# Value transposes of each cross-attention step placed ahead of the third output projection

### What does this kernel compute?

```python
def _L0_xattn_ref(query, key, value, position_ids, src_mask, Wq, Wk, Wv, Wo):
    q = (query @ Wq).reshape(nb, q_len, H, D).transpose(0, 2, 1, 3)     # H 32, D 128
    k = (key @ Wk).reshape(nb, q_len, KVH, D).transpose(0, 2, 1, 3)     # KVH 8
    v = (value @ Wv).reshape(nb, q_len, KVH, D).transpose(0, 2, 1, 3)
    q = q * cos + _rotate_half(q) * sin
    k = k * cos + _rotate_half(k) * sin
    k, v = jnp.repeat(k, GROUPS, axis=1), jnp.repeat(v, GROUPS, axis=1)
    scores = jnp.einsum('bhqd,bhkd->bhqk', q, k) / jnp.sqrt(jnp.float32(D))
    attn = jax.nn.softmax(jnp.where(mask == 0, -1e9, scores), axis=-1)
    x = jnp.einsum('bhqk,bhkd->bhqd', attn, v)
    return x.transpose(0, 2, 1, 3).reshape(nb, q_len, H * D) @ Wo

x = x + _L0_attn_ref(_layernorm(x, axis=-1), ...)
x = x + _L0_xattn_ref(_layernorm(x, axis=-1), ctx_4096, ctx_4096, pos_BxS2, mask_BxSxS2_ik0, ...)
x = x + _L0_ffn_ref(_layernorm(x, axis=-1), ...)
```

### Which lines change?

In every step but the first, the four value transposes of `turn_values2` come ahead of the third output projection of the step before, and no longer between the third and the fourth. No instruction is added or removed.

```diff
                     attend2(i - 1, 2)
                     attend2(i - 1, 3)
                     projected(1)
-                    projected(2)
                 if first:
                     project_out1(NT - 1)
                     pe.wait_ge(ln_lo, 2 * NT - 1)
                 turn_values2(i)
                 if not first:
+                    projected(2)
                     projected(3)
                 scores2(i, first)
```

### Where does the old version spend its time?

One profiled execution on the slowest core, in us unless ns is written; L12 is line 12 of the kernel. 1 busy time (PEld: TensorE's weight loads), 2 busy tenths in 40 slices (PEclk: granted clock), 3 DMA queues, 4 the chain that ended last, 5 costly groups with the idle time before them and its releaser, 6 DMA issues.

```text
span 809.7 us, 14039 instructions
## 1 busy us (share of the span) xinstructions
PE 725.3 (90%) x5024; PEld 586.5 (72%) x5024; DVE 582.4 (72%) x920; ACT 363.2 (45%) x934; POOL 536.0 (66%) x491
## 2 busy tenths in 40 slices
PE   5768998679599999999999999999999999999584
PEld 4658896567477777878777787877778778777451
DVE  5685668875486867668686766868676686868887
ACT  4587787663243434344343534433353443334332
POOL 3675767876586659558675955867595586756246
PEclk9898999989799999999999999999999999999796
DMA  8000000013042010201101020120102010000002
GB/s 319 2 1 2 1 2 14 26 66 117 6 138 71 10 53 0 78 0 52 66 12 52 0 78 0 52 68 10 52 0 78 0 52 13 0 26 1 1 24 81
DMA packets 9518, 32.80 MB, mean 41 GB/s; under 512 B 1296, under 2 KB 1424, under 8 KB 7056
## 3 DMA queue, kind: packets, MB, share of 16 engines
q1 hardware_dynamic: 9104, 31.37, 11.1%
q0 software_dynamic: 384, 1.05, 0.5%
HBM read 30.32 MB, written 2.10 MB: 40 GB/s over the span
## 4 chain that ended last, share of the span: by engine, by line
PE 55%; DVE 20%; POOL 11%; issue 8%; ACT 4%; DMA 2%; SPq 0%; POOLq 0%; DVEq 0%; ACTq 0%
PE bank L356 14%; PE bank L358 13%; PE bank L357 13%; PE bank L549 6%; POOL rot_sb L1093 3%; DVE o2l_sb L1324 2%; PE both L578 2%; DVE xn_sb L1216 2%; POOL xn_sb L965 2%; POOL q2l_sb L965 2%; DVE rot_sb L1314 1%; PE bank L471 1%; POOL rest_sb L965 1%; PE both L356 1%; PE both L358 1%
## 5 line engine op out<-in xcount | busy, mean ns | idle before, releaser
L356 PE MATMUL bank<-xTh_sb,wqh_sb 128*128 128x512 f32 (+1 forms) x320 | 123.0, 384 | 0.9 <-DVE xn_sb L1307 0.6
L357 PE MATMUL bank<-xTl_sb,wqh_sb 128*128 128x512 f32 (+1 forms) x320 | 119.6, 374 | 0.0
L358 PE MATMUL bank<-xTh_sb,wql_sb 128*128 128x512 f32 (+1 forms) x320 | 119.5, 374 | 0.0
L356 PE MATMUL bank<-woh_sb,o2h_sb 128*128 128x512 f32 x256 | 106.5, 416 | 13.7 <-DVE o2l_sb L1324 13.7
L357 PE MATMUL bank<-wol_sb,o2h_sb 128*128 128x512 f32 x256 | 101.9, 398 | 0.0
L358 PE MATMUL bank<-woh_sb,o2l_sb 128*128 128x512 f32 x256 | 101.8, 398 | 0.0
L1302 DVE TENSOR_TENSOR rot_sb<-bank,cos_sb 128x512 f32<-128x512 f32 x80 | 55.3, 692 | 54.5 <-PE bank L358 23.0
L1330 DVE TENSOR_TENSOR x_sb<-x_sb,bank 128x512 f32<-128x512 f32 x64 | 43.9, 687 | 57.4 <-PE bank L358 56.9
L1116 POOL TENSOR_TENSOR s_sb<-s_sb,rs_sb 128x512 f32<-128x512 f32 x30 | 30.7, 1044 | 73.7 <-DVE rs_sb L1433 73.7
L356 PEld LDWEIGHTS bank<-woh_sb,o2h_sb 128*128 128x128 f32 x256 | 48.6, 190 | 32.3 <-issue 16.6
L356 PEld LDWEIGHTS bank<-xTh_sb,wqh_sb 128*128 128x128 f32 x320 | 60.6, 189 | 14.7 <-issue 1.0
(11 more groups left out here) (221 smaller groups left out, 2358.8 us busy)
## 6 DMA issues: line engine op xcount, KB each, us to landing
wq_raw_sb<-wq SPq DMA_DIRECT2D x9, 1024.0 KB, 7.0
wo_raw_sb<-wo SPq DMA_DIRECT2D x8, 1024.0 KB, 4.7
wv_raw_sb<-wv SPq DMA_DIRECT2D x9, 256.0 KB, 2.7
wk_raw_sb<-wk SPq DMA_DIRECT2D x9, 256.0 KB, 3.0
x_sb<-x SPq DMA_DIRECT2D x8, 256.0 KB, 7.8
wq_raw_sb<-ctxT SPq DMA_DIRECT2D x2, 1024.0 KB, 5.0
out<-x_sb SPq DMA_DIRECT2D x8, 256.0 KB, 2.0
s_sb<-mask SPq DMA_DIRECT2D x4, 128.0 KB, 4.5
```

The source lines that it names most:

```text
L356: nc.tensor.matmul(o, lhs[0], rhs[0], start=first, stop=False)
L357: nc.tensor.matmul(o, lhs[0], rhs[1], start=False, stop=False)
L358: return nc.tensor.matmul(o, lhs[1], rhs[0], start=False, stop=last)
```

### How long did it take before?

| what | before |
|---|---|
| time, median of 3 runs | 811.16 us (808.81 to 811.17) |
| the profiled execution's own time | 811.49 us |
| its span | 809.7 us |
| TensorE busy | 725.3 us (90%) |
| VectorE, GpSimd, ScalarE busy | 582.4, 536.0, 363.2 us |
| mean granted TensorE clock | 0.962 |
| TensorE idle before L356 for `o2l_sb` | 13.7 us, 16 times |

### What was expected?

The prediction took TensorE to bound the cross-attention steps. Seven even steps at 0.44 us each gave 3.1 us, and 811.2 - 3.1 = 808.1 us, faster by 0.38%, with a range of 805.8 to 810.8 us.

### Did it help?

The edit saved 0.53% of the run time.

| what | before | after |
|---|---|---|
| time, median of 6 runs | 810.82 us (808.5 to 811.6) | 805.71 us (805.34 to 806.92) |
| the profiled execution's own time | 811.49 us | 806.65 us |
| its span | 809.7 us | 804.8 us |
| TensorE busy | 725.3 us | 724.0 us |
| TensorE idle before L356 for `o2l_sb` | 13.7 us, 16 times | 10.0 us, 16 times |

The ratio is 0.9947 with a 95% interval of 0.993 to 0.9963: 4.3 us faster, between 3.0 and 5.7. The last three rows of the table cut the span in three. The 15 changed steps lie in the middle one, and it is 3.4 us shorter.

What follows compares the result with a forecast made beforehand.

Steps and rivals of the forecast that it cites:

- TensorE sets the pace of these steps: Cross-attention steps: TensorE is busy nearly without a break, its only idle times being short waits for VectorE's `o2l_sb`.
- the gain can only be a filled wait: Ahead of the third output projection: no work changes, so only the 0.44 us of transposes filling a 0.79 us wait counts.
- an even step gains 0.44 us: Even steps: transposes end inside the 0.79 us wait before the third projection, so the scores begin 0.44 us earlier.
- the other engines shift with TensorE: Head of the next step: VectorE, ScalarE and GpSimd wait for TensorE's results, so they should shift with it.
- the odd steps have no wait at the third projection: Odd steps: `o2l_sb` ends at 391.91, before TensorE arrives at 392.24; transposes trade places with 2.8 us of projection, winning nothing.
- 7 steps gain: Even steps past the first number 7, each gaining 0.44 us, for a sum of 3.1 us.
- a denser stream may cost clock: Over some 540 us of steps, losing 0.01 of clock costs 5.6 us, giving 813.7 us; slower by over 0.3%: chance 0.04.
- The mean of 0.962 in the forecast: TensorE's mean granted clock, from which the forecast considered a loss of 0.01 over the steps.

### Why was the prediction right, and where it was short?

The main cause: four value transposes that stood behind a waiting matmul now run during its wait. TensorE waited 0.79 us for VectorE's `o2l_sb` ahead of the third output projection in each even step, and waits 0.32 us now; each even step is 0.46 us shorter (35.49 to 35.03 us). With the transposes moved in the even steps alone, the kernel took 807.16 us against 810.34. With them done twice over in that place, it took 806.44 us, and an odd and an even step together took 70.30 us, as with the four transposes alone (70.29; 70.77 before): the place itself was free.

- That TensorE sets the pace of these steps and that the gain can only be a filled wait: right. Moved in the odd steps alone, the same transposes gave 810.13 us against 810.34, a ratio of 1.0002.
- That an even step gains 0.44 us: right, 0.46 in the trace. It is the transposes' own time up to the next matmul (430.90 - 430.55 = 0.35 us) and the slower start of the stream behind them: the first two matmuls after transposes start 0.32 us apart, where others start 0.23 apart. Behind a wait the stream has that slow start anyway (0.33), so it is now paid once and not twice. In the trace of before:

```profile
430.90 0.48 PE L356 MATMUL bank<-woh_sb,o2h_sb 128*128 128x512 f32 x1
431.22 0.40 PE L357 MATMUL bank<-wol_sb,o2h_sb 128*128 128x512 f32 x1
```

- That the other engines shift with TensorE: right. The scores' last operand, `q2l_sb`, is still 2.2 us early, and from 285 to 740 us TensorE waited for nothing but `o2l_sb`, before (9.6 us, 13 times) and after (6.5 us, 13 times).
- That the odd steps have no wait at the third projection and that 7 steps gain: this was the step that fell short. It was read from one odd step of the loop. There the first output projection waits 0.69 us for the first half of `o2l_sb`, and behind that wait TensorE comes to the third projection after the second half is done. The last step is odd too, but GpSimd splits no weights in it, the first half is there 1.03 us sooner, and the wait, 0.74 us, stands ahead of the third projection. The last step gained 0.47 us (35.32 to 34.85) with the whole change and 0.46 with the transposes moved in the odd steps alone. Eight steps gain, not seven, so the sum would have been 3.5 us and not 3.1. In the trace the eight gained 3.7 us and the odd steps of the loop lost 0.28, 0.15 of it in step 1, which leaves 3.4 between the first scores of step 0 and those of step 15. That the loss comes from the change is not shown.
- That a denser stream may cost clock: it did not. TensorE was granted 1.00 of its clock from 230 to 740 us before and after. The mean of 0.962 in the forecast comes from stretches outside these: before the change it was 0.50 from 215 to 222 us and again from 760 to 770 us.
- The forecast time of 808.1 us was too high: the median is 805.71 us, 0.1 us under the low end of the range. The interval of the ratio allows a gain of 3.0 to 5.7 us, and the 3.4 us of the steps lie in it. The two profiled executions differ by 4.9 us, and 1.2 of these lie ahead of the first scores of step 0, where the change moves nothing. In the six profiled executions of this study that point lies anywhere from 214.54 to 218.40 us with the same instructions ahead of it. So what is above 3.4 us is not shown to be the change's. Whether some of it is stays open.

The order of the program matters here. In the trace of before, the transposes' operand was written by 404.81 us (row below), and VectorE's last read of their bank ended at 416.16 us, and yet they ran only behind the waiting projection, at 430.55 us:

```profile
404.21 0.60 ACT L773 ACTIVATE xn_sb<-bank 128x512 f32<-128x512 f32 x1 [7.42 <-PE bank L358]
```

The Trainium skill, in "TensorE: Matmul & The Clock Gate", section "Step-by-step: what each phase is for", says that the engine may pull weight loads ahead while the matmuls stay in program order; by that rule only the program can fill such a wait, and this trace agrees: the third projection started at 427.65 us and the transposes behind it 2.9 us later.

### What carries over to other kernels?

Where a saturated engine still has short waits, look for ready work that stands behind each of them in program order, and move it ahead. Here the gain of a step was the moved work's own time where the wait was longer than that, and nothing where there was no wait. Count those steps from the trace, kind by kind and with the first and the last step apart: here odd and even steps waited at different projections, and the last step was of the other kind. The best place differs by step as well: moved ahead of the first projection in odd steps, the same four transposes brought another 3.6 us in the trace of the steps (the kernel took 803.78 us).

### What did the runs show of the hardware?

A break in the stream of the output projections costs TensorE some 0.1 us by itself. Their matmuls of 512 columns start 0.23 us apart, but the first two behind four transposes start 0.32 us apart, and the first two behind a wait 0.31 to 0.34. Where a wait follows the transposes, this is paid once.

With the transposes of the odd steps ahead of their first output projection, that projection started 0.05 us after `o2l_sb` ended (382.98 + 1.23 = 384.21, start 384.26). In the same place without transposes it was 0.14 us (383.36 to 383.50), so it started 0.09 us sooner. With the 0.44 us that the transposes and their slow start cost where they stood, this makes 0.53, and an odd step gained 0.52. Why it starts sooner there, but not at the third projection (0.13 us with four or eight transposes ahead), wasn't settled.
